# The copy of the next feed-forward's second weights, moved from GpSimd to ScalarE

**Profiler page.** How to read it: one execution, slowest core, us unless ns; L and a number is a source line. 1 busy time by engine, 2 the same in 40 slices (tenths; PEclk the granted TensorE clock), 3 DMA queues, 4 the chain that set the end, 5 groups by cost and what they waited for, 6 DMA issues and landing times.

```text
span 3362.4 us, 158051 instructions
## 1 busy us (share of the span) xinstructions
PE 3202.1 (95%) x64570; PEld 2756.5 (82%) x64570; DVE 2748.6 (82%) x5172; ACT 2741.9 (82%) x4522; POOL 2972.7 (88%) x3540
## 2 busy tenths in 40 slices
PE   7999769999999999999999999999999999999997
PEld 5677448888888888888888888888888888888886
DVE  7777577888888888888888888888888888888886
ACT  4777457888888888888888888888888888888885
POOL 5687478999999999999999999999999999989995
PEclk9999889999999999999999999999999999999999
DMA  2000013222223222223222233222232222332222
GB/s 62 5 8 8 12 44 89 75 75 73 64 74 96 75 75 69 63 74 101 75 70 68 70 95 79 72 68 72 69 101 75 68 70 63 82 89 74 74 66 74
DMA packets 162047, 228.51 MB, mean 68 GB/s; under 512 B 42392, under 2 KB 60768, under 8 KB 161760
## 3 DMA queue, kind: packets, MB, share of 16 engines
q1 hardware_dynamic: 161888, 226.85, 25.2%
HBM read 21.00 MB, written 4.19 MB: 7 GB/s over the span
## 4 chain that ended last, share of the span: by engine, by line
PE 65%; POOL 12%; issue 7%; ACT 2%; DVE 1%; POOLq 0%; SPq 0%; DMA 0%; DVEq 0%; ACTq 0%
PE ring L1423 9%; PE ring L1382 8%; PE ring L1432 8%; PE proj L1373 7%; PE score L1401 6%; PE proj L1375 6%; PE proj L1374 6%; POOL by_cos L1253 4%; PE ring L1408 4%; PE ring L1485 3%; PE ring L1476 2%; POOL by_cos L1259 2%; POOL weightsb L1264 2%; PE ring L1477 2%; PE ring L1478 2%
## 5 line engine op out<-in xcount | busy, mean ns | idle before, releaser
L1253 POOL TENSOR_TENSOR by_cos<-by_cos,by_sin 128x1024 f32<-128x1024 f32 x384 | 915.4, 2384 | 20.2 <-DVE by_sin L1657 20.2
L1259 POOL TENSOR_TENSOR by_cos<-by_cos,norms 128x1024 f32<-128x1024 f32 x384 | 732.2, 1907 | 20.1
L1655 DVE TENSOR_TENSOR by_cos<-proj,turns 128x512 f32<-128x512 f32 x768 | 522.0, 680 | 186.7 <-PE ring L1382 118.2
L1373 PE MATMUL proj<-qkv_hi,xs_hib 128*128 128x512 f32 x1152 | 536.0, 465 | 31.3 <-ACT vb L1520 11.9
L1657 DVE TENSOR_TENSOR by_sin<-proj,turns 128x512 f32<-128x512 f32 x768 | 523.0, 681 | 0.0
L1541 ACT ACTIVATE squares<-proj 128x512 f32<-128x512 f32 x768 | 445.2, 593 | 28.3 <-PE proj L1375 16.3
L1661 DVE TENSOR_REDUCE sumsb<-squares 128x16 f32<-128x1024 f32 x384 | 464.3, 1209 | 0.0
L1375 PE MATMUL proj<-qkv_hi,xs_lob 128*128 128x512 f32 x1152 | 460.8, 400 | 0.0
L1374 PE MATMUL proj<-qkv_lo,xs_hib 128*128 128x512 f32 x1152 | 460.3, 400 | 0.5 <-issue 0.5
L1423 PEld LDWEIGHTS ring<-pTb,v_win 64*64 64x64 f32 x24576 | 382.1, 136 | 40.3 <-issue 37.2
L1382 PE MATMUL ring<-ident,by_cos 128*128 128x128 f32 x3072 | 411.5, 277 | 1.7 <-issue 1.5
(11 more groups left out here) (188 smaller groups left out, 7363.2 us busy)
## 6 DMA issues: line engine op xcount, KB each, us to landing
v_win<-vb SPq DMA_DIRECT2D x1152, 128.0 KB, 2.3
v_win<-vb SPq DMA_DIRECT2D x768, 64.0 KB, 2.0
in_qkv<-L_ffn_Wqkv SPq DMA_DIRECT2D x12, 768.0 KB
wo<-L_ffn_Wo SPq DMA_DIRECT2D x12, 256.0 KB, 4.0
x_tok<-L_attn_x SPq DMA_DIRECT2D x8, 256.0 KB, 4.7
residual<-x_tok SPq DMA_DIRECT2D x8, 256.0 KB, 2.0
in_w<-L_ffn_W SPq DMA_DIRECT2D x12, 170.5 KB
in_qkv<-residual SPq DMA_DIRECT2D x1, 1536.0 KB, 6.7
```

The costliest lines, as they stand in the source:

```text
L1253: nc.gpsimd.tensor_tensor(both, both, by_sin[:, j, :], ALU.add).then_inc(e[f"{w_}_added"].sem, 1)
L1259: nc.gpsimd.tensor_tensor(heads, heads, inverse, ALU.mult).then_inc(e[f"{w_}_ready"].sem, 1)
L1373: nc.tensor.matmul(out, xs_hi[:, tile], qkv_hi[:, cols], start=True, stop=False)
L1655: nc.vector.tensor_tensor(of_heads(by_cos[:, t % 2, j, cols]), heads, table(0), ALU.mult)
```

**Old kernel.**

| what | before |
| --- | --- |
| time, median of 3 runs | 3357.97 us (3355.26 to 3359.26) |
| the profiled execution's own time | 3364.21 us |
| its span | 3362.4 us |
| busy PE / DVE / ACT / POOL | 95% / 82% / 82% / 88% |
| chain that ended last: PE / POOL / issue / ACT | 65% / 12% / 7% / 2% |
| mean granted TensorE clock | 0.981 |

**Reference program.**

```python
def ffn_layer(x, g, bln, W1, b1, W2, b2):
    mu = x.mean(-1, keepdims=True)
    var = ((x - mu) ** 2).mean(-1, keepdims=True)
    xn = (x - mu) / jnp.sqrt(var + 1e-05) * g + bln
    hg = xn @ W1 + b1
    a, gate = jnp.split(hg, 2, -1)
    return a * jax.nn.gelu(gate, approximate=False) @ W2 + b2
...
for i in range(DEPTH):          # DEPTH = 6
    x = attn_layer(shift_tokens(x), Wqkv[i], q_scale[i], k_scale[i], Wo[i]) + x
    x = ffn_layer(shift_tokens(x), ln_g[i], ln_b[i], W1[i], b1[i], W2[i], b2[i]) + x
```

**Change tried.** The 128x384 copy of `in_w2` into `w2` leaves GpSimd's list and joins the end of ScalarE's step `NF`. Its signal `p_w2` is now given by ScalarE; GpSimd still waits for it after the low part of W1, ahead of telling the DMA queue that the landing tiles are free. The copy happens six times in an execution, as before.

```diff
         if engine == "Pool" and name == "FP" and at is not None and at % STEPS == LAG and end is None:
-            steps += [(("NF",), 0, "", at // STEPS), (("NL",), 0, "", at // STEPS)]
+            steps.append((("NL",), 0, "", at // STEPS))
...
-                elif kind == "NF":
-                    pool.wait_ge(loaded, all_loaded(new))
-                    wait_half(pool, "y_full", when, 0)
-                    nc.gpsimd.tensor_tensor(w2[:, :, :], in_w2[:, :, :], ones[:, :].unsqueeze(1).broadcast_to([P, FC, D]),
-                                            ALU.mult).then_inc(p_w2, 1)
...
                     copy(w1_hi[:, :, :], in_w1[:, :, :]).then_inc(p_w1_hi, 1)
+                    wait_half(act, "y_full", when, 0)
+                    copy(w2[:, :, :], in_w2[:, :, :]).then_inc(p_w2, 1)
```

**Forecast.** TensorE was taken to bound most of the kernel, GpSimd the head of a layer. Five heads at 0.97 us less 0.2 us gave about 4.6 us (0.14%) and 3353.4 us, range 3350.6 to 3357.2 us.

**After the run.** About level: a run takes 0.24% less time than it did.

The changed kernel takes 3351.60 us (median of 12 runs, 3345.31 to 3358.39), the kernel before 3359.64 us in its 12 runs (3355.26 to 3366.34). The ratio is 0.9976, with a 95% interval of 0.9968 to 0.9984: 8.0 us or 0.24% faster, between 0.16% and 0.32%. The two profiled executions differ by 12.0 us.

What follows compares the result with a forecast made beforehand.

Steps and rivals of the forecast that it cites:

- the change takes 0.97 us out of the chain through GpSimd at each of five heads: Heads of layers two to six: the low part of W1 and then f_rstd come 0.97 us earlier.
- ScalarE's copy, put at 0.42 us, falls into a gap of 0.3 us that remains: Layer head: ScalarE's copy delays emptying proj about 0.42 us; projections still end 0.3 us ahead of the spread.
- the first layer loses 0.2 us at the spread: First layer: GpSimd's copy was off the chain, nothing is won; ScalarE's delay may cost 0.2 us.
- what is won at the spread stays won: Behind the spread: the chain is TensorE's without gaps, so the 0.97 us per head is kept.
- The sum, 5 x 0.97 less 0.2, about 4.6 us: Whole kernel: gain at five heads less the first layer's loss, about 4.6 us or 0.14%.
- The time: Whole kernel: predicted at 3353.4 us, with a range of 3350.6 to 3357.2 us.
- The likeliest outcome named, within 0.2%: Whole kernel: time within 0.2% of before, chance 0.78; faster by over 0.2% was given 0.17.
- The forecast that it would not be slower: Whole kernel: slower by over 0.2% given chance 0.05; strongest slower case 3360.5 us, ScalarE's 0.42 us delaying TensorE in six layers.

**Why the prediction was right in its head and short in its sum.**

The main cause of the measured 8.0 us is in two parts. About half, 3.9 us in the traces, is the one that was forecast: the copy stood on GpSimd ahead of the f_rstd that TensorE waits for, at five of six layer heads (the cycle in which a layer's weights are copied), and it is gone from there. The stretches of four cycles around the heads of layers two to five, and of three around the sixth, took 567.15 us before and 563.23 after. The other part was not forecast: at the turns from one layer's loop to the next, where TensorE stands for 2.9 us until GpSimd has written `weightsb`, TensorE met less of the lowered clock behind that stall. The five turns took 333.49 us before and 330.34 after, 3.1 us less. In a second execution of each kernel it was 332.14 and 328.79, 3.3 us less, and there the kernel before lost another 1.5 us to the lowered clock at one head.

These are single executions. Over all runs the mean granted clock rose from 0.983 to 0.985, and a rough estimate from 24 runs of the changed kernel and 61 of the kernel before puts 2.7 us of the gain down to it: the time falls by 1.6 us for each 0.001 of mean clock, and at the same mean clock the changed kernel is 5.7 us faster. By the runs the clock's share is thus about a third, by the traces, where the heads give 3.9 of 8.0 us, up to a half.

- That the change takes 0.97 us out of the chain through GpSimd at each of five heads: right. TensorE's two waits at the head, 0.71 us for `proj` to be emptied by ScalarE and 1.68 us for f_rstd, became 1.12 and 0.32, together 0.95 us less, and f_rstd followed the one before it by 31.2 instead of 32.2 us in each of these five layers.
- That ScalarE's copy, put at 0.42 us, falls into a gap of 0.3 us that remains: right at the spread, the step of TensorE that reads f_rstd. The remaining wait is 0.32 us, and ScalarE's next instruction starts 0.41 us after the copy.
- That the first layer loses 0.2 us at the spread: not seen there. From the variance's matmuls to the spread it took 3.10 us before and 3.09 after. A loss of 0.1 to 0.2 us came later, in the third cycle behind it, which took 29.32 and 29.33 us in two executions after, and 29.19 and 29.15 before.
- That what is won at the spread stays won, since the chain behind it is TensorE's without gaps: this step failed, by a little. Of 0.95 us per layer, 0.71 to 0.78 stay over the four cycles around a head in layers two to five. With an extra copy on ScalarE alone, and GpSimd's left where it was, these four cycles took 119.47 us instead of 119.27: ScalarE's copy costs its 0.2 us, only later than was looked for, and in every layer. Which wait it is there was not traced.
- The sum, 5 x 0.97 less 0.2, about 4.6 us: for the heads it is near (3.9 us). For the kernel it is short by nearly half, because it had no term for the clock, which was left out without a reason. The row that would have warned is in the trace of before: a stall of 2.92 us at every turn with the clock at 0.50 behind it.
- The time, 3351.6 us, lies in the range of 3350.6 to 3357.2, but by luck in part: the kernel before measured 3359.64 us over 12 runs and not the 3357.97 of the first three, from which a gain of 8.0 us would have led to 3350.0, below the range. The likeliest outcome named, within 0.2%, did not come: it is 0.24% faster, with an interval of 0.16% to 0.32%. The forecast that it would not be slower held.

What moves the clock at the turns is settled only in part. It does not need the change. With the copy left on GpSimd but put behind f_rstd the turns fell to 324.01 us and the kernel to 0.9969 of before (0.9958 to 0.9981), though its heads gave only 1.4 us; and the kernel before with an extra matmul in every cycle, and nothing else edited, had its five turns at 327.08 us instead of 333.49. Nor is it the length of the stall alone: with the copy behind f_rstd, stalls of 2.92 to 2.95 us were followed in one execution by turns of 66.78, 65.28 and 63.98 us.

That the moment at which the stall comes decides, and so the length of the layer, is a reading that fits, but it is not shown. The copy behind f_rstd shortens a layer by only 0.3 us and changed the turns; an extra copy on ScalarE lengthens it by 0.2 us and left them at 66.6 us each. The extra matmul lengthened the layer but also shortened the stalls, at four of five turns from 2.92 to 2.73 to 2.76 us, so a shorter stall may be what helped there. And the attempt to bring the old turns back, by lengthening the changed kernel, overshot the old length and gave turns of 64.1 to 66.7 us. Which moments are good ones, and whether the moment decides at all, stays open.

The Trainium skill's page "TensorE: Matmul & The Clock Gate", Part 1, says that the window of activity behind the clock gate is free-running and does not start anew with a kernel, so that the same kernel meets it differently from run to run. The traces agree: in two executions of the unedited kernel before, the fifth turn took 66.80 and 65.26 us, and in two of the changed kernel the second turn took 65.25 and 66.47.

**What to carry to other kernels.**

Work that stands on an engine's list just ahead of a value that the bottleneck waits for costs its time in full (0.94 to 0.98 us of 0.97 here), unless that engine waits there anyway, as in the first layer. Move it to an engine whose delay ends in a wait that is there anyway, and count that engine's own cost in the cycles behind as well (0.2 of 0.95 us here). Work that is only put behind the awaited value on the same full engine comes back at the next value: that kept 0.3 us per layer, where moving it kept 0.7 to 0.8.

When a small edit moves the time by more than its own stretch, cut both traces at a recurring instruction and compare stretch by stretch with the granted clock beside it. Here a third to a half of the gain was the clock. With the copy only put behind f_rstd it was most of it, 9.5 us at the turns against 1.4 at the heads. Such a gain may go with the next edit that shifts the schedule.

**What the runs showed of the hardware.**

A stall of TensorE of 2.9 us, at every turn from one layer to the next, cost nothing (turn of 64.0 us, granted clock 1.00), 1.3 us (65.3, at 0.97) or 2.7 us (66.7, at 0.95) in lowered clock behind it, in the same kernel with the same work. In the kernel before it cost the most in all five turns of its first trace, and in four of five of its second. That an expensive answer can repeat so regularly, and yet differ in kernels whose layer of 477 us is shorter by under 1 us ahead of the turn, was not expected.

The same copy of 128x384 elements took 1.00 us on GpSimd, as a multiplication with ones, and 0.51 us on ScalarE; the next instruction started 0.97 and 0.41 us after it.
